# Decoder of four layers on one core: the delta attention takes its decays from rows and its key norms from a diagonal, the last cross stage adds to x in place, and two attention stages are put in another order

**Profiler page.** The page is one execution under the profiler, slowest core; times in us unless marked ns, Lnnn a source line. Parts: engine busy times, 40 slices in busy tenths (PEclk is TensorE's granted clock), DMA queues, the critical chain, the costliest instruction groups (busy, mean ns, idle before and its releaser), DMA issues. The chain is left out here.

```text
span 6235.8 us, 85737 instructions
## 1 busy us (share of the span) xinstructions
PE 5358.3 (86%) x34520; PEld 3454.8 (55%) x34520; DVE 3074.8 (49%) x5171; ACT 2093.9 (34%) x2790; POOL 788.6 (13%) x1206
## 2 busy tenths in 40 slices
PE   6339996799999999997977888885699998699798
PEld 4225553466666666665545666663455554344454
DVE  6762223666677676653413565655422226444322
ACT  2211112555555555542223454442111112233211
POOL 2100000332424243240200000000000002000000
PEclk7559997898899899887678999997799998699899
DMA  1114441111111111110100000000244431100143
GB/s 51 22 32 123 126 123 37 35 33 44 29 43 36 33 46 32 42 36 10 30 14 9 13 9 8 13 9 21 71 124 125 123 119 28 42 21 18 25 121 109
DMA packets 373140, 309.34 MB, mean 50 GB/s; under 512 B 235236, under 2 KB 276074, under 8 KB 371616
## 3 DMA queue, kind: packets, MB, share of 16 engines
q1 hardware_dynamic: 372800, 304.59, 17.2%
HBM read 269.76 MB, written 30.11 MB: 48 GB/s over the span
## 5 line engine op out<-in xcount | busy, mean ns | idle before, releaser
L558 DVE TENSOR_TENSOR f_act_g<-f_act_g,f_pu 128x512 f32<-128x512 f32 x288 | 198.1, 688 | 1091.4 <-ACT f_act_g L526 1091.4
L2552 DVE SCALAR_TENSOR_TENSOR a_conv<-a_f,a_cw,a_conv 128x504 f32<-128x504 f32 (+2 forms) x768 | 528.4, 730 | 375.4 <-ACT a_conv L2448 366.3
L526 ACT ACTIVATE f_act_g<-f_pg 128x512 f32<-128x512 f32 x288 | 171.8, 597 | 1365.8 <-PE f_pu L480 1365.7
L2648 PE MATMUL a_f<-g_xT,a_w 128*128 128x512 f32 x1024 | 527.9, 664 | 71.7 <-DVE a_conv L2552 47.3
L497 PE MATMUL f_py<-f_w_out,f_hidden 128*128 128x256 f32 x2304 | 551.0, 382 | 7.0 <-DVE f_hidden L563 7.0
L480 PE MATMUL f_pg<-g_xT,f_w_in 128*128 128x512 f32 x1152 | 548.2, 599 | 0.0
L497 PEld LDWEIGHTS f_py<-f_w_out,f_hidden 128*128 128x128 f32 x2304 | 440.1, 192 | 194.4 <-issue 139.9
L480 PE MATMUL f_pu<-g_xT,f_w_in 128*128 128x512 f32 x1152 | 542.2, 593 | 0.0
L2648 PEld LDWEIGHTS a_f<-g_xT,a_w 128*128 128x128 f32 x1024 | 211.7, 214 | 307.2 <-issue 260.5
L480 PEld LDWEIGHTS f_pu<-g_xT,f_w_in 128*128 128x128 f32 x1152 | 220.0, 191 | 277.0 <-issue 277.0
L2612 DVE SCALAR_TENSOR_TENSOR g_x_tok<-a_b,a_scale,g_x_tok 128x256 f32<-128x256 f32 x512 | 224.3, 480 | 182.4 <-PE a_b L2748 175.9
(11 more groups left out here) (471 smaller groups left out, 9349.7 us busy)
## 6 DMA issues: line engine op xcount, KB each, us to landing
f_w_in<-in_f_in_w SPq DMA_DIRECT2D x288, 256.0 KB, 3.0
f_w_out<-in_f_out_w SPq DMA_DIRECT2D x288, 128.0 KB, 2.0
f_scale<-f_comb SPq DMA_DIRECT2D x280, 128.0 KB, 3.1
f_scale<-f_comb SPq DMA_DIRECT2D x76, 256.0 KB, 3.4
a_w<-in_a_w SPq DMA_DIRECT2D x16, 512.0 KB, 3.8
n_blocks<-a_N SPq DMA_DIRECT2D x256, 32.0 KB, 1.7
a_Nd<-n_blocks SPq DMA_DIRECT2D x64, 128.0 KB, 2.3
x_blocks<-a_Xd SPq DMA_DIRECT2D x16, 512.0 KB, 3.0
```

The costliest lines, as they stand in the source:

```text
L558: dve.tensor_tensor(act_g[u][:, :], act_g[u][:, :], pu[u][:, :], ALU.mult).then_inc(gated, 1)
L2552: last = dve.scalar_tensor_tensor(out, v3(f[j % 2][:, :], SEQ)[:, :, 0:SEQ - back_by], cw[(n // NBLK) % 2][:, j, TAPS - 1 - back_by:TAPS - ...
L2648: last = pe.matmul(f[j % 2][:, :], w[u][:, c, j * P:(j + 1) * P], G.xT[:, c, (n % NBLK) * BLK:(n % NBLK + 1) * BLK], start=(c == 0), stop= ...
```

**Old kernel.**

| | us |
|---|---|
| three runs | 6168.57, 6228.48, 6177.2 (median 6177.2) |
| the profiled execution, its span | 6237.58, 6235.8 |
| a0 | 0 to 247.7 |
| a1 set-up, a1 loop | 1001.9 to 1034, 1034 to 2938.7 |
| x1 | 2956.6 to 3128.2 |
| x3, LayerNorm behind it | 5359.4 to 5861.3, 5861.3 to 5883.9 |
| share of the span that PE, DVE, ACT, POOL are busy | 86%, 49%, 34%, 13% |

**Task.**

```python
# a0: attention through random features sin(p), cos(p) of normalised q, k
qp, kp = _softmax_kernel(q, R), _softmax_kernel(k, R)
out = einsum('bhsf,bsfd->bhsd', qp, einsum('bhsf,bhsd->bsfd', kp, v)) @ Wo.T + bo
# a1: gated delta rule, 32 value heads, 16 key heads of 128
conv = silu(sum(xp[:, j:j + T] * conv_w[:, j] for j in range(4)))   # q, k, v
q, k = l2norm(q) * 128 ** -0.5, l2norm(k)
S = S * alpha; v_new = (v - S k) * beta; S = S + k v_new; o = S q   # 64 steps
og = o * silu(z); out = (og * rsqrt(mean(og * og) + eps) * w) @ W_out
# x1: 32 heads of 8, q and k RMS-normed, softmax, times v
# x3: 8 heads, softmax over features m of q^T k, times v; q = x, k = v = ctx
```

**Patch.**

- a0: three `gap` buffers; POOL and ACT work two tiles ahead, and POOL's `part(t + 2)` waits until product t of DVE is made (before: `part(t + 1)` until the sum of tile t - 1 was taken). PE's `tail` and ACT's copy `a_oT` stand first in a slot; features are split over two slots, and each of the first three slots has one projection.
- x1: DVE spreads the first two tiles before the last reciprocal, and PE's first score stands before the last `expand`.
- a1: the running sums of g are made once in `delta_gates`, turned, sent to DRAM and sorted there; each step fetches two rows of them over 64 partitions (`c_row`), and DVE subtracts and clips in place of `gates` and `decay_sums`. The key norms come from the diagonal of the key products (`kd`). The taps of the convolution stand between other DVE work, `gate` before `scaled_decays`, and `add_y` in two halves. `conv` lies in `G.y`.
- x3: adds to x in place on POOL, two `o` buffers; no load block; the keys (`kone`, three buffers) hold a row of ones per head, and DVE puts minus the maxima into that row of x (`add_neg`); the second scores are cut into 256 columns and lie pairwise between the first scores of the next tile.

```diff
-ADDS_TO_X = {"x1", "a0", "a3", "a1", "f0", "f2", "f3"}
+ADDS_TO_X = {"x3", "x1", "a0", "a3", "a1", "f0", "f2", "f3"}
...
-                    if t >= 2:
-                        pool.wait_ge(z["sim_taken"], t - 1)
+                    if t >= AHEAD:
+                        pool.wait_ge(z["prod_made"], t - AHEAD + 1)
...
-                    if t + 1 < TILES:
-                        part(t + 1)
+                    if t + AHEAD < TILES:
+                        part(t + AHEAD)
...
                 for t, b, i in slots:
-                    if i == 0 and b + 1 < NBLK:
-                        features(b + 1)
-                    if b + 2 < NBLK:
-                        if i == 0:
-                            project(b + 2, 0)
-                            project(b + 2, 1)
-                        if i == 2:
-                            project(b + 2, 2)
-                            values(b + 2)
                     if 2 <= t < TILES + 2:
                         tail(t - 2)
+                    if i < 2 and b + 1 < NBLK:
+                        features(b + 1, i)
+                    if b + 2 < NBLK:
+                        if i < NC3:
+                            project(b + 2, i)
+                        else:
+                            values(b + 2)
...
                 spread(0)
                 spread(1)
+                invert(NBLK - 1)
+                scale(NBLK - 1)
...
+                score(0)
                 expand(NBLK - 1)
                 pe.wait_ge(z["normed"], NBLK * NS)
-                score(0)
...
+                def add_neg(t):
+                    dve.wait_ge(z["m_turned"], t + 1)
+                    if t >= 2:
+                        dve.wait_ge(z["shifted"], (t - 1) * UNITS)
+                    for j in range(GR):
+                        dve.scalar_tensor_tensor(xneg[t % 2][:, j, :], pM[:, j * D:(j + 1) * D], row_of[:, j:j + 1],
+                                                 G.x_tok[:, t, :], ALU.mult, ALU.add).then_inc(z["neg_added"], 1)
...
+                        for i in range(UNITS):
+                            maximum(t + 1, i)
+                            if i == 0 and t:
+                                divide(t - 1)
+                        add_neg(t + 1)
...
+                    for b in range(2):
+                        if more:
+                            last = first(t + 1, 2 * k + side, b)
+                        second(t, k, g[b], 0)
+                    if more:
+                        last.then_inc(z["scored"], 1)
+                    for b in range(2):
+                        last = second(t, k, g[b], 1)
+                    last.then_inc(z["shifted"], 1)
...
+                sp.wait_ge(ct_kept, 1)
+                for q in range(TPB):
+                    sp.dma_start(by_problem[q * P:(q + 1) * P].rearrange("n s i -> n (s i)"), cT[:, q, :]).then_inc(c_away, 16)
+                sp.wait_ge(c_away, TPB * 16)
+                for r in range(2):
+                    sp.dma_start(c_rows[:, r], by_problem[:, r].rearrange("(n j) i -> n j i", j=2 * TPB)).then_inc(c_sorted, 16)
+                sp.wait_ge(c_sorted, 32)
...
-                    act.activation(E[:, :, :], v3(kb[:, :], SEQ), ACT.Exp).then_inc(z["exped"], 1)
+                    act.activation(E[:, :, :], gap[:, :, :], ACT.Exp).then_inc(z["exped"], 1)
...
-                    act.activation(sq[:, :, :], conv[n % 2][:, 0:2, :], ACT.Square).then_inc(z["squared"], 1)
+                    act.activation(sq[:, :], conv[n % 2][:, 0, :], ACT.Square).then_inc(z["squared"], 1)
...
-                    dve.tensor_tensor(gt[:, :, :], of_block(g_all, n), rows(upto[:, :], PROBS), ALU.mult).then_inc(z["gt_ready"], 1)
+                    dve.tensor_tensor(gap[:, :, :], c_row[n % 2][:, :, :], of_block(c_all, n), ALU.subtract).then_inc(z["apart"], 1)
+                    dve.wait_ge(z["apart"], n + 1)
+                    dve.tensor_scalar(gap[:, :, :], gap[:, :, :], 0.0, None, ALU.min).then_inc(z["decayed"], 1)
...
-                    for j in range(2):
-                        for t in range(TPB):
-                            last = pe.matmul(eb[:, j * TPB + t:j * TPB + t + 1], sq[:, j, t * P:(t + 1) * P], one[:, :],
-                                             start=True, stop=True)
+                    for t in range(TPB):
+                        last = pe.matmul(eb[:, t:t + 1], sq[:, t * P:(t + 1) * P], one[:, :], start=True, stop=True)
...
-                    if is_block(new):
-                        decay_sums(new)
```

More of the change, by code:

```diff
@@ L668, in _ @@
                 part(0)
+                part(1)
                 add_turned(1, 1)
@@ L853, in _ @@
                 project(1, 0)
-                features(0)
+                features(0, 0)
+                features(0, 1)
                 project(1, 1)
@@ new lines, in ready_second, with second @@
+                def ready_second(t, k, side):
+                    n = t * QUADS + k
+                    if side == 0:
+                        pe.wait_ge(z["neg_added"], GR * t + 2 * (parts[k][1] + 1))
+                    if n:
+                        pe.wait_ge(z["exped"], 2 * n - 1 + side)
+                def second(t, k, g, b):
+                    c, half = parts[k]
+                    j = 2 * half + b
+                    return pe.matmul(pS[:, g, b * D:(b + 1) * D], kone[t % DEEP][quad[g], j, c * P:(c + 1) * P],
+                                     xneg[t % 2][quad[g], j, :], start=True, stop=True)
@@ L1852, in attend @@
                     last.then_inc(z["attended"], 1)
                 pe.wait_ge(z["set_up"], 2)
+                pe.wait_ge(z["s_here"], 32)
                 for i in range(UNITS):
-                    scores(0, i)
+                    ready_first(0, i)
+                    for b in range(2):
+                        last = first(0, i, b)
+                    last.then_inc(z["scored"], 1)
                 turn_maxima(0)
                 for t in range(TILES):
-                    more = t < TILES - 1
@@ L2393, in blocks_in, with fetch_sums @@
                                          x_blocks[at:at + PROBS].rearrange("j i m -> i j m")).then_inc(z[f"x_here{b}"], 16)
+                def fetch_sums(n):
+                    if n >= 2:
+                        sp.wait_ge(z["apart"], n - 1)
+                    for s in range(2):
+                        sp.dma_start(c_row[n % 2][half[s], :, :].rearrange("p j i -> p (j i)"),
+                                     c_rows[n, s:s + 1].rearrange("o j i -> o (j i)").to_broadcast([SEQ, PROBS * SEQ])
+                                     ).then_inc(z[f"c_here{n % 2}"], 16)
                 sp.wait_ge(z["set_up"], 1)
+                fetch_sums(0)
                 fetch_front(0)
@@ L2547, in convolve @@
-                def convolve(n, pair_):
-                    dve.wait_ge(z["tapped"], n * 4 + 2 * pair_ + 2)
-                    for back_by in range(1, TAPS):
-                        for j in (2 * pair_, 2 * pair_ + 1):
-                            out = v3(conv[n % 2][:, j, :], SEQ)[:, :, back_by:]
-                            last = dve.scalar_tensor_tensor(
-                                out, v3(f[j % 2][:, :], SEQ)[:, :, 0:SEQ - back_by],
-                                cw[(n // NBLK) % 2][:, j, TAPS - 1 - back_by:TAPS - back_by], out, ALU.mult, ALU.add)
-                        if back_by < TAPS - 1:
-                            step(last)
-                    last.then_inc(z["convolved"], 1)
+                        dve.wait_ge(z["exped"], n)
@@ new lines, in convolve @@
+                def convolve(n, pair_, back_by):
+                    if back_by == 1:
+                        dve.wait_ge(z["tapped"], n * 4 + 2 * pair_ + 2)
+                    for j in (2 * pair_, 2 * pair_ + 1):
+                        out = v3(conv[n % 2][:, j, :], SEQ)[:, :, back_by:]
+                        last = dve.scalar_tensor_tensor(
+                            out, v3(f[j % 2][:, :], SEQ)[:, :, 0:SEQ - back_by],
+                            cw[(n // NBLK) % 2][:, j, TAPS - 1 - back_by:TAPS - back_by], out, ALU.mult, ALU.add)
+                    if back_by < TAPS - 1:
+                        step(last)
+                    else:
+                        last.then_inc(z["convolved"], 1)
@@ L2750, in project_y @@
                     last.then_inc(z["y_made"], 1)
-                def decay_sums(n):
-                    pe.wait_ge(z["gt_ready"], n + 1)
-                    if n:
-                        pe.wait_ge(z["kq_kept"], n)
-                    for r in half:
-                        last = pe.matmul(kb[r, :], after[r, :], gt[r, :, :], start=True, stop=True)
-                    last.then_inc(z["decayed"], 1)
                 def project_z(n):
```

366 lines of the change are left out of this document (207 added, 159 removed).

**After the run.** Change in run time: -3.0%.

The changed kernel takes 6011.1 us (median of four runs, 5996.0 to 6019.3) where the kernel before takes 6178.8 in the same comparison: a ratio of 0.970, 95% interval 0.965 to 0.974. The forecast was 6030 with a range of 5930 to 6155. The profiled execution after has a span of 6017.5 us, 218.3 less than that of before; that one was itself 59 us above its median, this one 8 above its own.

What follows compares the result with a forecast made beforehand. Stages add up, PE's work bounding the longest, the a1 loop. Terms of -45, +14, -81, -3, -43 and -4 sum to -162, from 6237.6 us to 6076; 46 off for slow steps gives 6030, range 5930 to 6155.

Steps and rivals of the forecast that it cites:

- a0: Stage a0: DVE's idle time and its slowed product shrink, -45 us in sum, bounds +10 and -62.
- The 30 us for the order: a0: with PE's `tail` and ACT's copy first, two thirds of DVE's 44.2 us idle time go.
- the 15 for the buffers: a0: POOL's subtraction no longer runs beside DVE's product, freeing at most 18 us; 15 taken.
- a1 set-up: Added matmuls, copies, transposes and DMAs cost 11 us; first fetch, fill and drain add 3, together +14.
- a1 loop, PE's work: PE loses half of `norm_sums` and `decay_sums`, so its full-clock step falls from 25.55 to 23.6 us.
- a1 loop, the new wait: PE waits for `join` before `sum_squares`, 0.5 us a step; step 24.1 us, loop -81 over 56 steps.
- The clock: a1 loop: the stretch behind which half speed begins gets shorter; 46 of the slow steps' 100 us go.
- x1, LayerNorm: x1: first score no longer behind the last scaling, -3 us; LayerNorm behind x3: four additions go, -4.
- x3: Stage x3: start 17 us earlier, tiles 26.4 instead of 28.06 us (24.5 at full clock), together -43.
- the clock did not turn against the kernel: Rival: slow steps spread in a1, perhaps x3 too, 6306 or 6421 us; slower from 35 more slow steps; chance 0.06.
- DVE did become the bound: Rival: DVE bounds the a1 step, the loop gains nothing and a0 only 10 us: 6146 us; chance 0.12.
- The third rival: a1 loop: the slow steps go entirely, 6076 - 100 = 5976 us; chance 0.15.

Runs made afterwards that it cites:

- experiment 6: Changed kernel with a0's old orders on PE, ACT and DVE, keeping three `gap` buffers and POOL's subtraction behind the product: a0 258.7 us (changed kernel 199.1).
- experiment 9: Changed kernel with a0's new orders but two `gap` buffers and POOL's old wait: a0 220.8 us (before 247.7, changed kernel 199.1).
- experiment 1: Changed kernel with `join` on DVE ahead of `scaled_decays` and `attention`: 5935.7 us in one run, a1 loop 1687.9.
- experiment 2: Changed kernel with only 2 of the 31 elimination steps of POOL's inversion in the a1 loop: loop 1698.7 us, 65 less.
- experiment 3: Changed kernel with the key norms made by PE again (eight matmuls in `norm_sums`, no diagonal on DVE): a1 loop 1880.4 us, 116 more.
- experiment 5: Kernel before with only the four query matmuls of `norm_sums`, query sums standing in for key norms: a1 loop 1849.1 us, 56 less than before.
- experiment 12: Kernel before with half of `norm_sums`, and DVE taking the sums ahead of the last taps (`take_norms`), for which `merge_left` waits: a1 loop 1758.2 us.
- experiment 10: Changed kernel with x3's reciprocal in two halves, one behind each of the first two maxima: x3 436.5 us, 26.6 less; 5985.3 in one run.
- experiment 4: Changed kernel with the three taps of the convolution's second half in one piece ahead of `variance`, `scales` and `add_y`: a1 loop 1794.7 us, 31 more.

**Why the prediction was right, and where it was not.**

- *a0* (-45, measured -48.6): the sum came out, the split did not, so that part is luck. The 30 us for the order and the 15 for the buffers fell with experiments 6 and 9: the order alone wins 27, the buffers alone cost 11. The step that failed took the two as independent; the order of the instructions, by the waits ACT's, joins them. DVE's sum (L771, now L774) takes 2.29 us in every tile, 11 of them beside POOL's subtraction. The Trainium skill (GPSIMD Engine Reference, 1. Specifications) names contention for instructions with two SBUF inputs, and the sum has one; the trace agrees.
- *a1 set-up* (+11, measured +11.8): the sum was right; no run takes its terms apart.
- *a1 loop, PE's work* (23.6 us): right, 23.59 at full clock. DVE's rows ahead of `join` came as sized: `join` ends at 14.7 us into the free step.
- *a1 loop, the new wait* (0.5 us in each step): right in place, wrong in shape. It is about 0.1 in the steps without POOL and 0.7 to 1.5 in 21 steps beside POOL's inversion, and half speed adds more; averaged over the steps, the excess is 60 / 53 = 1.1 us, twice my term. Experiments 1 and 2 show both causes.
- *The clock* (46 off): right in direction. The slow steps of the earlier trace rows are gone, and experiment 3 brings them back with the full `norm_sums`. But the shorter sums alone, which the forecast built on, don't suffice (experiment 5). The step that failed is the remark that the small `take_norms` "changes only the order": by experiments 5 and 12 it is what keeps PE from waiting inside the thin stretch, and in the kernel before it decides over 91 us (1849 against 1758). Nor are the slow steps all that differs between runs: a3 moved by 7.6 us with the clock.
- *The loop as a whole* (-127, measured -140.5): two misses went against each other, and that was luck. I took 46 us off for the old slow steps, and all 100 went; I put 28 us on for the new wait (0.5 in 56 steps), and the new long steps cost 60. With 1.96 x 56 = 110 at full clock the measured terms give 110 + 100 - 60 = 150; 140.5 were measured, and I have not taken the rest apart.
- *x1, LayerNorm* (-3, -4): -4.7 and -4.6.
- *x3* (-43, measured -38.8): the start came as forecast, 17 us earlier. The 15 tiles won 16 us and not 25, and the end of the stage, which the sum left out, came 5 us earlier. The term that was mis-sized is the tile. Taking the two long waits of the maxima back to 1.32 gives, as an estimate, 27.2 - 0.95 - 1.37 = 24.9 us at full clock, where I had 24.5, and a loss of 2.3 by the clock, where I had carried over 1.9 from before. With the division in halves (experiment 10) the tiles behind the first are 25.15 on average, 1.0 over full clock.
- *The rivals*: the clock did not turn against the kernel (the 35 more slow steps that it needed were counted from the profiled run; from the median of 6177.2 they are 25). DVE did become the bound, in 21 of 53 steps only, and that, with the half speed behind it, cost 60 us rather than the 81. The third rival came true at its place: the old slow steps went entirely, but the new long steps took back more than half of it.

**What to carry to other kernels.**

Where a change makes the bounding engine faster, look for the instruction at which it now waits, and ask whether the work ahead of that instruction on the other engine has to stand there: moving `join` ahead of six rows it does not depend on, three of them wide products, won 76 us, over half of what the whole change won in that loop. Look first at waits in or beside a stretch of thin matmuls, since half speed can follow them: a wait of 0.5 us removed there was worth 91 us (0.58 in each of 56 steps, 32 in all, and the rest by the clock). Before you deepen a buffer, follow the waits around it: in a0 the old orders closed a ring through it, and the deeper buffer alone cost 11 us.

**What I had not expected of the hardware.**

- Half speed begins at different places of the same step: behind `norm_sums`, behind a wait of 0.51 us before `merge_left`, or behind one of 1.48 before `sum_squares`. With half the sums and `join` early, not one `outputs` of 64 was slow (experiment 1). A wait alone does not do it: in the commonest step of experiment 4 (24.56 us, 27 times) PE waits 0.7 us before `project_y`, and the clock stays at 1.00.
- The granted clock goes with the rows. In the slow step of the earlier trace rows it is 0.53 from `outputs` on, and 1.00 in the 9.9 us behind (columns of the earlier trace rows):

```profile
2055.60:2070.10 14.50, 14.50 (x114) 10.37 (x113) 6.27 (x14) 3.79 (x8) 0.00 (x0) 0.53 0.33 100
2070.10:2080.00 9.90, 9.90 (x46) 6.46 (x45) 6.49 (x14) 5.08 (x6) 0.00 (x0) 1.00 0.32 49
```

- POOL's small inversion rows, at most 256 columns wide, lengthen DVE's products from 0.69 to 1.1 and 1.2 us, though POOL is busy in only a third of the loop.
